# A graph network in four passes on one core: passes without GpSimd's drain, 27 units gathered ahead, rows four ticks behind edges, older scatters

## The chip, the core and the metric

The kernel runs on one core of a Trainium2 chip. The metric is the device time of one execution in microseconds (us), the median of several runs.

The five engines of a core run side by side and meet through semaphores: TensorE (PE; its weight loads are PEld in the profile), VectorE (DVE), ScalarE (ACT), GpSimd (POOL) and SyncE (SP). SP, ACT and POOL also issue DMAs. The same 16 DMA engines move the data of all three.

## What is computed

There are 50,000 nodes with 96 features and 25,000 edges, sorted by `dst`. Both layers gather the features of each edge's source node, sum messages over the edges of each target node and pass the result through small matrices. Cut to what matters:

```python
h = relu(layernorm(x))
# layer 0: two SAGE convolutions
#   mean over the edges of h[src] by dst, @ Wl.T + bl + h @ Wr.T; relu between
x = x + conv2(relu(conv1(h)))
h = relu(layernorm(x))
# layer 1
e = concat(h[src], edge_attr)
m = gelu(e @ mW1 + mb1) @ mW2 + mb2
g = sigmoid(gelu(e @ gW1 + gb1) @ gW2 + gb2)
agg = segment_sum(m * g, dst)
u = gelu(concat(h, agg) @ uW1 + ub1) @ uW2 + ub2
out = x + layernorm(h + u) * ln_g + ln_b
```

## The kernel before, in words

**Two kinds of work.** The nodes' rows are cut into 49 steps of 1,024 rows (`STEPS`; 128 partitions, 8 rows each), the edges into 49 units of 512 edges (`UNITS`; four tiles of 128, `Q` = 4). Rows are loaded and stored by plain DMAs that SP issues. The edges' source rows are gathered by indirect DMAs that POOL issues, four for a unit, one for each tile (`gather`, L457), and the sums over each target node are scattered by four more (`scatter`, L462).

**Four passes** over DRAM tables follow one another (`run`, L105 to 112). Each is a block in which every engine has its own instruction stream; behind it POOL clears the pass's semaphores (L110) and all engines meet in a barrier (L111). Pass 1 normalizes, does convolution 1 and writes `first`; pass 2 does convolution 2 and writes `second`; pass 3 does the edge network, writes the aggregate to `third`, and for the rows writes `both` and `before`; pass 4 joins them into `out` and has no edges. Ahead of the passes a first block (L231) loads indices and weights, and a second one (L328) would sort the edges, and does nothing for sorted input.

**The order in a pass is written by hand.** `ticks(count, (lag, part), ...)` makes an engine run, in tick t, each part on unit t - lag, in the order listed. VectorE's order is the function `step`, which gets the unit numbers by lag from `at_lags`. In pass 3 rows and edges share VectorE's small statistics: `bn`, `total`, `var_eps`, `rstd` and `shift` have 8 columns for the rows and 4 for the edges, and one chain of about 15 small instructions (`moments`, `guess_root`, `improve`, `shift_by`) works on all 12 in each tick.

**POOL's order.** In pass 1, `put(u)` (the scatter of unit u) is preceded by gathers until `max(AHEAD + u // 2, u + 10)` units are fetched. The first `TAIL_UNITS` = 28 units go to 14 slots in the end of `same`, which holds the masks and is not filled there yet, the rest to six slots. `fetch(u)` from unit 14 on waits for the messages of the unit that had the slot. `put(0)` waits until all 25 fills of `first` have landed (`s_filled1`; SP issues two of them in a tick, at L229), as the scatter overwrites filled rows. `put(u)` waits for `result` (VectorE, L663). VectorE's `finish(u)` waits until unit u - 8 is scattered (eight `sums` slots). In pass 2 POOL's tick is fetch(t), put(t - 5), with four slots each for gathered rows and sums; in pass 3 it is fetch(t), put(t - 8), with four slots of gathered rows (`fetch(u)` waits for `normed_done`, ACT L1296) and three of sums. In pass 3 the result of unit u comes in VectorE's tick u + 6 (`copy_sums`, L1242). TensorE computes it in `weigh` (L1412), which shares the PSUM bank `OUT` with the rows' `multiply_rows` (L1442).

**The end of a pass.** POOL waits until all its scatters have landed. Then comes the end of the block, where each engine runs a DRAIN, then the semaphores' clearing with a DRAIN of POOL's own, then the barrier.

Of the kernel before, what the change touches and what calls it, by code (L numbers as in the profile page):

```python
# [5 lines left out]
INT32 = mybir.dt.int32  # L6
# [45 lines left out]
AHEAD = 20  # L52
ROW_SCRATCH = 100
TAIL_SLOTS = 14
TAIL_UNITS = 28
# [34 lines left out]
def gnn_kernel(nc, x, src, dst, edge_attr, Wl1t, bl1, Wr1t, Wl2t, bl2, Wr2t, mW1, mb1, mW2, mb2, gW1, gb1, gW2, gb2,  # L90
               uW1, ub1, uW2, ub2, ln_g, ln_b, out):
    ctx = ExitStack()
    with ctx:
# [128 lines left out]
        WEIGHT_LOADS = 21  # L222

# [7 lines left out]
        with nc.Block() as block:  # L231
            @block.sync
            def _(sp):
# [5 lines left out]
                sp.dma_start(fill2[:, :], bl2.broadcast_to([FILL_LINES, D])).then_inc(s_fill_rows, 16)  # L239
                sp.wait_ge(s_line, 16)  # L240

            @block.scalar
            def _(act):
                loads = [(wr1[:, :], Wr1t), (wl1[0:D, 0:D], Wl1t), (wl1[D:W, 0:D], bl1),
                         (wr2[:, :], Wr2t), (wl2[0:D, :], Wl2t), (wl2[D:W, :], bl2),
                         (mw1[:, :], mW1), (gw1[:, :], gW1), (mb1c[:, :], mb1), (gb1c[:, :], gb1),
                         (mw2[0:D, :], mW2), (mw2[D:W, :], mb2), (gw2[0:D, :], gW2), (gw2[D:W, :], gb2),
                         (uw1n[0:D, :], uW1[0:D, :]), (uw1e[:, :], uW1[D:2 * D, :]), (uw1n[D:W, :], ub1),
                         (uw2[0:D, :], uW2), (uw2[D:W, :], ub2),
                         (lng[:, :], ln_g.broadcast_to([P, D])), (lnb[:, :], ln_b.broadcast_to([P, D]))]  # L250
                assert len(loads) == WEIGHT_LOADS
# [76 lines left out]
        with nc.Block() as block:  # L328
# [153 lines left out]
        def refine(part, s, t, steps, before, to):  # L482

            dve = nc.vector
            y, a, v = guess[:, s, 0:t], factor[:, s, 0:t], var_eps[:, s, 0:t]
# [6 lines left out]
            if part == 2:  # L492
                return nc.vector.scalar_tensor_tensor(out=to[:, s, 0:t], in0=a, scalar=1.5, in1=y, op0=ALU.add,
                                                      op1=ALU.mult)

        def first_pass():
# [13 lines left out]
            assert (TAIL_UNITS + 6) * Q * P < EP - TAIL_SLOTS * Q * D and TAIL_UNITS % TAIL_SLOTS == 0  # L510
# [36 lines left out]
            with nc.Block() as block:  # L547
# [292 lines left out]
        def second_pass():  # L840
# [27 lines left out]
            with nc.Block() as block:  # L868
# [38 lines left out]
                def _(pool):  # L907
# [13 lines left out]
                    ticks(UNITS, (0, fetch), (5, put))  # L921
# [135 lines left out]
        def third_pass():  # L1057
# [49 lines left out]
            with nc.Block() as block:  # L1107
                @block.sync
                def _(sp):
# [32 lines left out]
                    ticks(UNITS, (3, keep), (0, load), (0, load_attr), (4, store))  # L1142
# [6 lines left out]
                def _(pool):  # L1149
# [12 lines left out]
                    ticks(UNITS, (0, fetch), (8, put))  # L1162
# [4 lines left out]
                def _(dve):  # L1167
# [10 lines left out]
                    def stats(u):  # L1178
                        dve.wait_ge(edge_added, u + 1)
                        for k in range(Q):  # L1180
                            at = k * 2 * D
                            nc.vector.bn_stats(bn[:, u % 2, T + k, :], edge_rows[:, u % 4, at:at + D])
# [8 lines left out]
                    def stats_of_rows(n):  # L1191
                        p = lines(n)
                        dve.wait_ge(rows_added, n + 1)
                        for k in range(T):
                            at = k * 2 * D
                            last = nc.vector.bn_stats(bn[0:p, n % 2, k, :], in_rows[0:p, n % 3, at:at + D])
                        last.then_inc(stats_done, 1)

                    def guess_root(u):

                        s = u % 2
                        dve.wait_ge(moment_steps, 4 * u + 4)
                        nc.vector.tensor_scalar(guess[:, s, :].bitcast(INT32), var_eps[:, s, :].bitcast(INT32),
                                                -0.5, ROOT_MAGIC, ALU.mult, ALU.add).then_inc(root_steps, 1)

                    def improve(u, round, part):
                        s = u % 2
                        if u >= 2 and round == 2 and part == 2:
                            dve.wait_ge(normed_done, u - 1)
                            dve.wait_ge(rows_normed, 2 * (u - 1))  # L1210
                        last = refine(part, s, T + Q, root_steps, ROOT_STEPS * u + 1 + 3 * round,
                                      rstd if round == 2 else guess)
# [3 lines left out]
                    def shift_by(u):  # L1216
                        s = u % 2
                        dve.wait_ge(rstd_done, u + 1)
                        nc.vector.scalar_tensor_tensor(out=shift[:, s, :], in0=total[:, s, :], scalar=-0.5,
                                                       in1=rstd[:, s, :], op0=ALU.mult,  # L1220
# [23 lines left out]
                    def step(new, gated, summing, finished):  # L1244
                        t = T + Q
# [15 lines left out]
                        if new is not None:  # L1261
                            dve.wait_ge(stats_done, new + 1)
                            moments(0, new % 2, t, moment_steps, 4 * new, total, var_eps)
                            moments(1, new % 2, t, moment_steps, 4 * new, total, var_eps)
                        if summing is not None:
                            carry(summing, 2, summed, through, carried)
                        if new is not None:
                            moments(2, new % 2, t, moment_steps, 4 * new, total, var_eps).then_inc(moment_steps, 1)
                        if finished is not None:
                            copy_sums(finished)  # L1270
                        if new is not None:
                            guess_root(new)
                            improve(new, 0, 0)
                        if summing is not None:
                            carry(summing, 3, summed, through, carried)
                        if new is not None:
                            improve(new, 0, 1)
                            improve(new, 0, 2)
                            for part in range(3):
                                improve(new, 1, part)  # L1280
                            for part in range(3):
                                improve(new, 2, part)
                            shift_by(new)

                    at_lags(UNITS, (0, 4, 5, 6), step)

                @block.scalar
                def _(act):
# [63 lines left out]

                    ticks(UNITS, (1, normalize), (2, lambda n: copy_rows(n, 0)), (2, gelus),
                          (1, lambda n: normalize_rows(n, 0)), (1, copy_cols), (1, lambda n: normalize_rows(n, 1)),
                          (3, tanh), (2, lambda n: copy_rows(n, 1)), (1, copy_row_cols))

                @block.tensor
                def _(pe):
                    def turn(u):
# [3 lines left out]
                        if u >= 1:  # L1363
                            pe.wait_ge(cols_done, u)
                            pe.wait_ge(rows_cols, 2 * u)
# [39 lines left out]
                    def weigh(u):  # L1405
# [4 lines left out]
                        pe.wait_ge(rows_copied, min(2 * (u + 4) + 1, 2 * STEPS))  # L1410
# [5 lines left out]
                    def turn_rows(n):  # L1416
                        p, s = lines(n), n % 3
                        for h in range(2):
# [3 lines left out]
                            if h == 1:  # L1422
                                pe.wait_ge(cols_done, n + 1)
# [6 lines left out]
                    def multiply_rows(n, h):  # L1430
# [4 lines left out]
                        if n >= 5 and h == 0:  # L1435
# [302 lines left out]
```

## Time and profile before

| | |
|---|---|
| median of 3 runs | 1975.77 us (1972.66 to 1981.26) |
| the profiled execution | 1977.26 us |
| its span, first to last instruction | 1975.7 us |
| POOL busy | 1289.2 us, 65% |
| TensorE matmuls, weight loads | 1510.4 us (76%), 1208.5 us (61%) |
| VectorE, ScalarE | 1098.5 us (56%), 1009.4 us (51%) |
| granted TensorE clock, mean | 0.872 |
| moved by DMA | 464 MB, 235 GB/s |

Busy matmuls are modelled, so their share is no measure of how near TensorE is to its peak. A gap between two instructions of an engine is put down to what ended it; "issue" means that nothing in the profile held it.

### The profile page before, as it was taken

Reading aid. Unit: us, or ns where it says so; the run is one execution under the profiler, and the core shown is the slowest. Engines: PE = TensorE matmul, PEld = TensorE weight load, DVE = VectorE, ACT = ScalarE, POOL = GpSimd, SP = SyncE. Lnnn points to the kernel's source line nnn. Section 1 sums busy time; section 2 is a strip of 40 time slices with the busy share of each in tenths; the row PEclk is TensorE's granted clock in tenths of the full one; section 3 lists DMA queues with packets and bytes.
Section 4 is the critical chain, followed back from the end, with each engine's and each line's share of the span. In section 5 each row is a group of like instructions: output and inputs, shape, how many; then the busy total and the mean of one; then the engine's idle time right before and its main releaser. Section 6 shows DMA issues by size and latency. Waiting matters only on the chain. (4 is left out here: it accounts for less than half of the span.)

```text
span 1975.7 us, 30510 instructions
## 1 busy us (share of the span) xinstructions
PE 1510.4 (76%) x9094; PEld 1208.5 (61%) x9094; DVE 1098.5 (56%) x4722; ACT 1009.4 (51%) x2550; POOL 1289.2 (65%) x1239
## 2 busy tenths in 40 slices
PE   2677886677737778776876599988999985888886
PEld 1566665565626666565655377877777773666664
DVE  3546754555403322332332577777777743888887
ACT  2556765566502222222221388787777742555554
POOL 5736777777757777777777547777777752333333
PEclk8778987878968888888888799899899987999997
DMA  8999986754339999967664578778777746999994
GB/s 239 264 247 282 276 227 178 198 145 130 99 132 298 293 296 311 282 208 213 208 202 108 170 253 285 255 255 263 238 249 245 256 133 225 318 319 319 318 320 142
DMA packets 371978, 464.19 MB, mean 235 GB/s; under 512 B 258292, under 2 KB 284148, under 8 KB 371752
## 3 DMA queue, kind: packets, MB, share of 16 engines
q1 hardware_dynamic: 326012, 381.39, 63.3%
q0 software_dynamic: 43904, 77.15, 13.5%
q10 hardware_dynamic: 1900, 3.71, 0.6%
q8 instruction: 75, 1.23, 0.3%
q14 instruction: 87, 0.71, 0.1%
HBM read 260.42 MB, written 205.01 MB: 236 GB/s over the span
## 5 line engine op out<-in xcount | busy, mean ns | idle before, releaser
L431 PE MATMUL psum<-ones,ident 128*128 128x512 f32 x468 | 227.2, 628 | 89.6 <-PEq L111 35.0
L462 POOL DMA_INDIRECT first<-work,half_i x196 | 194.9, 994 | 93.5 <-issue 58.5
L1525 POOL TENSOR_TENSOR rstd<-var_eps,minus_half 128x8 f32<-128x8 f32 x49 | 112.3, 2292 | 213.1 <-DVE var_eps L1578 213.1
L462 POOL DMA_INDIRECT third<-work,row_i x196 | 198.4, 1012 | 79.5 <-issue 57.0
L457 POOL DMA_INDIRECT work<-second,src_i x196 | 192.5, 982 | 81.5 <-issue 57.6
L457 POOL DMA_INDIRECT work<-first,src_i x196 | 196.1, 1001 | 70.8 <-issue 59.4
L462 POOL DMA_INDIRECT second<-work,half_i x196 | 196.9, 1005 | 63.4 <-issue 58.5
L937 DVE TENSOR_TENSOR work<-work 128x384 f32<-128x384 f32 x49 | 27.5, 560 | 372.3 <-DMA work<-first,src_i 372.3
L746 ACT ACTIVATE work<-work,shift,rstd 128x96 f32<-128x96 f32 (+1 forms) x392 | 150.2, 455 | 150.0 <-DVE shift L715 150.0
L450 DVE SCALAR_TENSOR_TENSOR aggs<-follows,aggs,psum 97x128 f32<-97x128 uint8 x585 | 198.3, 339 | 1.2
L431 PEld LDWEIGHTS psum<-ones,ident 128*128 128x128 f32 x468 | 89.7, 204 | 178.2 <-issue 123.2
L1643 ACT ACTIVATE same<-psum,shift,rstd 128x96 f32<-128x96 f32 (+1 forms) x392 | 131.6, 442 | 125.2 <-DVE shift L1587 125.2
L1009 PE MATMUL psum<-ident,work 128*96 128x128 f32 (+1 forms) x392 | 72.0, 333 | 115.6 <-DVE work L931 113.9
L793 PE MATMUL psum<-ident,work 128*96 128x128 f32 (+1 forms) x392 | 67.8, 311 | 110.5 <-ACT work L746 110.5
L1307 ACT ACTIVATE work<-work,shift,rstd 128x96 f32<-128x96 f32 (+1 forms) x392 | 150.2, 458 | 0.0
L457 POOL DMA_INDIRECT same<-in_x,src_i x112 | 111.1, 992 | 49.1 <-issue 48.5
L1024 PEld LDWEIGHTS psum<-wr,work 96*128 96x128 f32 (+1 forms) x784 | 120.5, 220 | 35.6 <-issue 17.9
L1009 PEld LDWEIGHTS psum<-ident,work 128*96 128x96 f32 (+1 forms) x392 | 50.4, 149 | 136.0 <-DVE work L931 129.8
L793 PEld LDWEIGHTS psum<-ident,work 128*96 128x96 f32 (+1 forms) x392 | 46.9, 141 | 137.0 <-ACT work L746 126.3
L993 ACT ACTIVATE work<-psum 128x384 f32<-128x384 f32 (+1 forms) x98 | 46.8, 490 | 159.1 <-PE psum L1024 103.7
L1442 PE MATMUL psum<-uw1n,work 97*128 97x96 f32 (+1 forms) x784 | 113.1, 290 | 15.1 <-ACT work L1319 11.9
L1679 PEld LDWEIGHTS psum<-uw,work 97*128 97x128 f32 (+1 forms) x784 | 104.8, 195 | 27.3 <-issue 2.6
(128 smaller groups left out, 3907.0 us busy)
## 6 DMA issues: line engine op xcount, KB each, us to landing
work<-in_x SPq DMA_DIRECT2D x96, 384.0 KB
work<-first SPq DMA_DIRECT2D x48, 768.0 KB
work<-second SPq DMA_DIRECT2D x48, 768.0 KB
both<-work SPq DMA_DIRECT2D x48, 768.0 KB
same<-both SPq DMA_DIRECT2D x48, 768.0 KB
first<-fill SPq DMA_DIRECT2D x25, 750.0 KB
second<-fill SPq DMA_DIRECT2D x25, 750.0 KB
third<-zeros SPq DMA_DIRECT2D x25, 750.0 KB, 14.1
```

Of the source, the lines that this page charges most:

```text
L431: nc.tensor.matmul(by_tile(bank(7, 512)), ident[:, :], ones[:, :].rearrange("p (a i) -> p a i", a=1).broadcast_to([P, Q, P]), start=True, ...
L450: nc.vector.scalar_tensor_tensor(out=aggs[0:W, s, k * P:(k + 1) * P], in0=follows[0:W, u * Q + k, :], scalar=before, in1=bank(4 + s, 512)[ ...
L457: pool.indirect_dma_start(to[:, k, :], None, table, at).then_inc(done, 16)
L462: pool.indirect_dma_start(table, at, of[:, k, :], None).then_inc(done, 16)
L746: last = nc.scalar.activation(normed[0:p, s, k * D:(k + 1) * D], x_rows[0:p, s4, k * D:(k + 1) * D], ACT.Relu, bias=shift[0:p, s, k:k + 1] ...
L793: last = nc.tensor.transpose(bank(v % 2, 512)[0:D, k * P:k * P + p], normed[0:p, s, (h * H + k) * D:(h * H + k + 1) * D], ident[0:p, 0:p])
L1009: last = nc.tensor.transpose(bank(v % 2, 512)[0:D, k * P:k * P + p], in_rows[0:p, s, at:at + D], ident[0:p, 0:p])
L1024: last = nc.tensor.matmul(bank(2 + h, 512)[0:p, k * D:(k + 1) * D], cols[0:D, v % 4, k * P:k * P + p], wr2[:, :], start=False, stop=k == H ...
L1307: last = nc.scalar.activation(in_rows[0:p, n % 3, at + D:at + 2 * D], in_rows[0:p, n % 3, at:at + D], ACT.Relu, bias=shift[0:p, s, k:k + 1 ...
L1442: last = nc.tensor.matmul(bank(OUT, 512)[0:p, k * D:(k + 1) * D], row_cols[0:W, h, k * P:k * P + p], uw1n[:, :], start=True, stop=True)
L1525: pool.tensor_tensor(rstd2[:, s, :], var_eps2[:, s, :], minus_half[:, :], ALU.pow)\
L1643: last = nc.scalar.activation(result_rows[0:p, s4, t * D:(t + 1) * D], bank(OUT + (2 * n + h) % OUTS, H * D)[0:p, k * D:(k + 1) * D], ACT. ...
```

## The change

- The blocks of the set-up and of all passes end without GpSimd's DRAIN (`no_gpsimd_drain=True`), and the barrier behind each pass is of semaphores alone (`sem_only=True`). `clear_and_free_semaphores` at L110 stays.
- Ten of the 21 weight loads are issued by SP instead of ACT.
- Pass 1: `AHEAD` is 27 instead of 20, with 16 tail slots instead of 14 and 32 tail units instead of 28.
- Pass 2: POOL's tick is fetch(t), put(t - 7). Pass 3: fetch(t), put(t - 9).
- Pass 3: all that belongs to the rows runs four ticks later on every engine (`ROWS_BEHIND` = 4), in the same order within a tick. In ticks 0 to 3 the small chain works on the edges' 4 columns alone, in ticks 49 to 52 on the rows' 8 alone. The waits are renumbered to match.

```diff
-AHEAD = 20
+AHEAD = 27
 ROW_SCRATCH = 100
-TAIL_SLOTS = 14
-TAIL_UNITS = 28
+ROWS_BEHIND = 4
+TAIL_SLOTS = 16
+TAIL_UNITS = 32
...
-            nc.all_engine_barrier()
+            nc.all_engine_barrier(sem_only=True)
...
+        LOADS_OF_ACT = 11
...
-        with nc.Block() as block:
+        with nc.Block(no_gpsimd_drain=True) as block:
...
+                sp.wait_ge(s_const, 1)
+                for dest, source in loads[LOADS_OF_ACT:]:
+                    sp.dma_start(dest, source).then_inc(s_weights, 16)
                 sp.wait_ge(s_line, 16)
...
-                for dest, source in loads:
+                for dest, source in loads[:LOADS_OF_ACT]:
                     act.dma_start(dest, source).then_inc(s_weights, 16)
...
-                    ticks(UNITS, (0, fetch), (5, put))
+                    ticks(UNITS, (0, fetch), (7, put))
...
-                    ticks(UNITS, (3, keep), (0, load), (0, load_attr), (4, store))
+                    ticks(UNITS, (3 + ROWS_BEHIND, keep), (ROWS_BEHIND, load), (0, load_attr), (4 + ROWS_BEHIND, store))
...
-                    ticks(UNITS, (0, fetch), (8, put))
+                    ticks(UNITS, (0, fetch), (9, put))
...
+                            last = nc.vector.bn_stats(bn[0:p, (n + ROWS_BEHIND) % 2, k, :], in_rows[0:p, n % 3, at:at + D])
+                        return last
...
+                    def columns(t):
+                        return (0 if t >= ROWS_BEHIND else T), (T + Q if t < UNITS else T)
...
+                    def improve(t, round, part):
+                        lo, hi = columns(t)
+                        if t >= 2 and round == 2 and part == 2:
+                            dve.wait_ge(normed_done, min(t - 1, UNITS))
+                            if t - 1 > ROWS_BEHIND:
+                                dve.wait_ge(rows_normed, 2 * (t - 1 - ROWS_BEHIND))
...
-                    def step(new, gated, summing, finished):
-                        t = T + Q
+                    def step(t, new, rows, gated, summing, finished):
+                        counted = new is not None or rows is not None
                         if gated is not None:
                             gates(gated)
                         if new is not None:
                             add_edges(new)
                         if gated is not None:
                             gate_messages(gated)
+                        if rows is not None:
+                            add_rows(rows)
                         if new is not None:
-                            add_rows(new)
-                            stats(new)
+                            last = stats(new)
                         if summing is not None:
                             carry(summing, 0, summed, through, carried)
-                        if new is not None:
-                            stats_of_rows(new)
+                        if rows is not None:
+                            last = stats_of_rows(rows)
+                        if counted:
+                            last.then_inc(stats_done, 1)
...
-                    at_lags(UNITS, (0, 4, 5, 6), step)
+                                improve(t, 2, part)
+                            shift_by(t)
+
+                    def number(t, lag):
+                        return t - lag if 0 <= t - lag < UNITS else None
+
+                    for t in range(UNITS + 6):
+                        step(t, number(t, 0), number(t, ROWS_BEHIND), number(t, 4), number(t, 5), number(t, 6))
...
-                        s, p = n % 2, lines(n)
-                        act.wait_ge(shift_done, n + 1)
+                        s, p = (n + ROWS_BEHIND) % 2, lines(n)
+                        act.wait_ge(shift_done, n + ROWS_BEHIND + 1)
...
-                    ticks(UNITS, (1, normalize), (2, lambda n: copy_rows(n, 0)), (2, gelus),
-                          (1, lambda n: normalize_rows(n, 0)), (1, copy_cols), (1, lambda n: normalize_rows(n, 1)),
-                          (3, tanh), (2, lambda n: copy_rows(n, 1)), (1, copy_row_cols))
+                    behind = ROWS_BEHIND
+                    ticks(UNITS, (1, normalize), (2 + behind, lambda n: copy_rows(n, 0)), (2, gelus),
+                          (1 + behind, lambda n: normalize_rows(n, 0)), (1, copy_cols),
+                          (1 + behind, lambda n: normalize_rows(n, 1)), (3, tanh),
+                          (2 + behind, lambda n: copy_rows(n, 1)), (1 + behind, copy_row_cols))
...
-                        pe.wait_ge(rows_copied, min(2 * (u + 4) + 1, 2 * STEPS))
+                        if u + 4 >= ROWS_BEHIND:
+                            pe.wait_ge(rows_copied, min(2 * (u + 4 - ROWS_BEHIND) + 1, 2 * STEPS))
...
-                        if n >= 5 and h == 0:
-                            pe.wait_ge(result, n - 4)
-                        if n >= 4 and h == 1:
-                            pe.wait_ge(result, n - 3)
+                        weighed = min(n + ROWS_BEHIND - 4 + h, UNITS)
+                        if weighed > 0:
+                            pe.wait_ge(result, weighed)
...
-                    ticks(UNITS, (2, lambda n: multiply_rows(n, 0)), (2, hide), (3, message), (1, turn), (6, weigh), (4, aggregate),
-                          (2, lambda n: multiply_rows(n, 1)), (1, turn_rows))
+                    behind = ROWS_BEHIND
+                    ticks(UNITS, (2 + behind, lambda n: multiply_rows(n, 0)), (2, hide), (3, message), (1, turn),
+                          (6, weigh), (4, aggregate), (2 + behind, lambda n: multiply_rows(n, 1)),
+                          (1 + behind, turn_rows))
```

The `Block` edit stands once here for six places. `guess_root`, `moments`, `improve` and `shift_by` take the tick instead of the unit and work on the columns that `columns(t)` gives; the rest of `step` is changed likewise.

## Rows read from the trace of the kernel before

**Rows 1.** The page: busy us (share of the span) xinstructions of each engine.
```profile
PE 1510.4 (76%) x9094; PEld 1208.5 (61%) x9094; DVE 1098.5 (56%) x4722; ACT 1009.4 (51%) x2550; POOL 1289.2 (65%) x1239
```

**Rows 2.** Waits of POOL: waited for: us in total, times, longest; last line 1096 to 1165.4.
```profile
POOL first L462 <- DMA first<-fill: 34.1, 1, 34.1
...
POOL third L462 <- DVE work L1242: 22.1, 8, 8.9
...
POOL second L462 <- DVE work L945: 4.3, 2, 4.0
...
POOL work L457 <- ACT work L1296: 16.3, 4, 5.4
```

**Rows 3.** POOL's timeline, pass 1: start, us, engine line, op, count [idle before <-releaser].
```profile
18.59 1.19 POOL L457 DMA_INDIRECT same<-in_x,src_i  x1 [15.29 <-issue]
...
119.63 0.94 POOL L457 DMA_INDIRECT same<-in_x,src_i  x1 [0.30 <-issue]
154.70 1.07 POOL L462 DMA_INDIRECT first<-work,half_i  x1 [34.13 <-DMA first<-fill]
...
561.49 0.96 POOL L462 DMA_INDIRECT first<-work,half_i  x1 [0.30 <-issue]
573.82 0.99 POOL L457 DMA_INDIRECT work<-first,src_i  x1 [11.37 <-POOLq L111]
```

**Rows 4.** By stretch: us, PE, PEld, DVE, ACT, POOL busy (x), PEclk, DMA share, GB/s.
```profile
118.60:154.70 36.10, 30.27 (x159) 24.70 (x160) 20.68 (x121) 19.84 (x53) 1.67 (x3) 0.76 0.97 244
```

**Rows 5.** Timelines of SP's queue (first line) and ACT's queue at the start.
```profile
3.66 0.42 SPq L239 DMA_DIRECT2D fill<-in_bl  x1
...
6.51 0.31 ACTq L254 DMA_DIRECT2D mw<-in_mb  x1
...
10.24 0.59 ACTq L255 DMA_DIRECT2D attr_sorted<-in_edge_attr  x1
```

**Rows 6.** Lines L547, L868, L1107, L110: ns min/median/max, first and last start.
```profile
L547 POOLq COMPARE_BRANCH  x1: 38/38/38, 563.7 to 563.7; - x1
L547 POOLq DRAIN  x1: 8224/8224/8224, 563.9 to 563.9; - x1
...
L868 POOLq DRAIN  x1: 3969/3969/3969, 1091.0 to 1091.0; - x1
...
L1107 POOLq DRAIN  x1: 4953/4953/4953, 1642.8 to 1642.8; - x1
...
L110 POOLq DRAIN  x4: 105/116/147, 572.3 to 1975.0; - x4
```

**Rows 7.** Timelines of ACT and of DVE in pass 1.
```profile
145.05 1.53 ACT L758 ACTIVATE msgs<-same,shift,rstd 128x96 f32<-128x96 f32 x4
...
164.26 0.56 DVE L663 TENSOR_TENSOR work<-psum,inv_deg 128x384 f32<-128x384 f32 x1 [5.06 <-DMA first<-work,half_i]
```

**Rows 8.** Timelines of POOL and of DVE in pass 3.
```profile
1096.51 0.99 POOL L457 DMA_INDIRECT work<-second,src_i  x1 [6.90 <-POOLq L111]
...
1165.30 0.99 POOL L462 DMA_INDIRECT third<-work,row_i  x1 [8.91 <-DVE work L1242]
...
1579.71 0.99 POOL L457 DMA_INDIRECT work<-second,src_i  x1 [0.30 <-issue]
...
1640.45 0.97 POOL L462 DMA_INDIRECT third<-work,row_i  x1 [0.30 <-issue]
...
1589.16 0.56 DVE L1175 TENSOR_TENSOR work<-work 128x384 f32<-128x384 f32 x1 [3.90 <-DMA work<-second,src_i]
...
1596.48 0.56 DVE L1242 COPY work<-psum 128x384 f32<-128x384 f32 x1 [2.22 <-PE psum L1412]
...
1627.49 0.56 DVE L1242 COPY work<-psum 128x384 f32<-128x384 f32 x1 [2.08 <-DMA third<-work,row_i]
```

**Rows 9.** ACT's timeline in pass 3: the first instruction of two following ticks.
```profile
1158.34 1.54 ACT L1296 ACTIVATE work<-work,shift,rstd 128x96 f32<-128x96 f32 x4
...
1167.16 1.53 ACT L1296 ACTIVATE work<-work,shift,rstd 128x96 f32<-128x96 f32 x4
```

More of the change, by code:

```diff
@@ L222, in gnn_kernel @@
         WEIGHT_LOADS = 21
+        LOADS_OF_ACT = 11
+        loads = [(wr1[:, :], Wr1t), (wl1[0:D, 0:D], Wl1t), (wl1[D:W, 0:D], bl1),
+                 (wr2[:, :], Wr2t), (wl2[0:D, :], Wl2t), (wl2[D:W, :], bl2),
+                 (mw1[:, :], mW1), (gw1[:, :], gW1), (mb1c[:, :], mb1), (gb1c[:, :], gb1),
+                 (mw2[0:D, :], mW2), (mw2[D:W, :], mb2), (gw2[0:D, :], gW2), (gw2[D:W, :], gb2),
+                 (uw1n[0:D, :], uW1[0:D, :]), (uw1e[:, :], uW1[D:2 * D, :]), (uw1n[D:W, :], ub1),
+                 (uw2[0:D, :], uW2), (uw2[D:W, :], ub2),
+                 (lng[:, :], ln_g.broadcast_to([P, D])), (lnb[:, :], ln_b.broadcast_to([P, D]))]
+        assert len(loads) == WEIGHT_LOADS
         def fill_half(engine, c, table, rows, done):
@@ L326, in gnn_kernel @@
         limit_base = scr[2]
-        with nc.Block() as block:
+        with nc.Block(no_gpsimd_drain=True) as block:
             @block.gpsimd
@@ L545, in first_pass @@
             result = sem("a_result")
-            with nc.Block() as block:
+            with nc.Block(no_gpsimd_drain=True) as block:
                 @block.sync
@@ L866, in second_pass @@
             result = sem("b_result")
-            with nc.Block() as block:
+            with nc.Block(no_gpsimd_drain=True) as block:
                 @block.sync
@@ L1105, in third_pass @@
             ROOT_STEPS = 9
-            with nc.Block() as block:
+            with nc.Block(no_gpsimd_drain=True) as block:
                 @block.sync
@@ L1213, in improve, with shift_by @@
                         if part == 2:
                             last.then_inc(rstd_done if round == 2 else root_steps, 1)
[L1216 to L1220, printed above, removed]
+                    def shift_by(t):
+                        s, b = t % 2, slice(*columns(t))
+                        dve.wait_ge(rstd_done, t + 1)
+                        nc.vector.scalar_tensor_tensor(out=shift[:, s, b], in0=total[:, s, b], scalar=-0.5,
+                                                       in1=rstd[:, s, b], op0=ALU.mult,
@@ L1259, in step @@
+                        if counted:
+                            last.then_inc(stats_done, 1)
                         if summing is not None:
                             carry(summing, 1, summed, through, carried)
[L1261 to L1264, printed above, removed]
+                        if counted:
+                            dve.wait_ge(stats_done, t + 1)
+                            moments_of(0, t)
+                            moments_of(1, t)
@@ L1265, in step @@
                         if summing is not None:
                             carry(summing, 2, summed, through, carried)
-                        if new is not None:
-                            moments(2, new % 2, t, moment_steps, 4 * new, total, var_eps).then_inc(moment_steps, 1)
+                        if counted:
+                            moments_of(2, t).then_inc(moment_steps, 1)
                         if finished is not None:
                             copy_sums(finished)
-                        if new is not None:
-                            guess_root(new)
-                            improve(new, 0, 0)
+                        if counted:
+                            guess_root(t)
+                            improve(t, 0, 0)
@@ L1274, in step @@
                         if summing is not None:
                             carry(summing, 3, summed, through, carried)
-                        if new is not None:
-                            improve(new, 0, 1)
-                            improve(new, 0, 2)
+                        if counted:
+                            improve(t, 0, 1)
+                            improve(t, 0, 2)
                             for part in range(3):
-                                improve(new, 1, part)
+                                improve(t, 1, part)
@@ L1485, in fourth_pass @@
             TURN, OUT = 0, 2
-            with nc.Block() as block:
+            with nc.Block(no_gpsimd_drain=True) as block:
                 @block.sync
```

50 lines of the change are left out of this document (19 added, 31 removed).

## The prediction

> **What bounds the kernel now.** I read the page's busy times first: GpSimd (POOL) is busy 65% of the span [rows 1], although in passes 1 to 3 it does little but issue 6 x 196 = 1,176 indirect DMAs. Then its timeline. Passes 1 to 3 are one nearly unbroken row of gathers and scatters, 0.97 us each with 0.30 us to the next, and what breaks it is short: the reader should see 34.13 us ahead of the first scatter, and 11.37 us between the last scatter of pass 1 and the first gather of pass 2 [rows 3]. So until 1641.4 us (the end of the last scatter [rows 8]) the end is set by the number of POOL's DMAs times their spacing, plus POOL's waits, plus what lies between the passes. Pass 4 (the remaining 334 us) is not touched by the edits. The waits of POOL, summed, are the list of what can be won [rows 2]: 34.1 for the fills of `first`; 22.1 in eight waits for pass 3's results, of which the longest, 8.9, is the first put's; 4.3 for pass 2's results; 16.3 in four waits at the front of pass 3 for `normed_done` of ScalarE (ACT). The ends of the passes do not stand in that list, as they are the sequencer's: GpSimd's DRAIN of 8.2, 4.0 and 5.0 us at L547, L868 and L1107 [rows 6].
>
> **The weight loads (start).** ACT's queue issues 21 weight loads and the attribute copy and ends at 10.24 + 0.59 = 10.8 us; SP's last fill-row load starts at 3.66 and takes 0.42 by the like rows [rows 5]. Ten loads move from ACT to SP: in the trace they are the stretch from 6.51 to 10.24, 3.7 us [rows 5]. SP then ends at about 4.1 + 3.7 = 7.8, ACT at 7.1, and the block's barrier comes 3.0 us sooner. In the new place the loads stand ahead of SP's wait for `s_line`, whose transfer was issued before them. What follows starts with row fills that keep the DMA engines full, so all of it moves by 3.0 us. Bounds: 0 if issuing on two queues at once halves the speed of each, 3.0 otherwise; I take **-3.0**, as single issues of 0.3 to 0.6 us show no crowding.
>
> **Gathering 27 units ahead (pass 1).** The 20 units, 80 gathers, take 18.59 to 120.6 us, 1.274 us each, and then POOL stands until 154.70, when the 25 fills have landed [rows 3]. 28 more gathers last 28 x 1.274 = 35.7 us and fit that hole. They carry 28 x 48 KB = 1.38 MB into a stretch in which the DMA engines are at 0.97 of their time with 244 GB/s [rows 4], so they push the fills back by at most 1.38 MB / 244 GB/s = 5.6 us. With the start's 3.0 us, the first put is at 154.7 - 3.0 + 5.6 = 157.3. POOL has its 27 units out by 15.6 + 108 x 1.274 = 153.2, so what is late next is still the fills, by 4 us. The new tail slots (16 for 14) make `fetch(26)` wait for 11 units of messages; in the trace the eleventh unit's messages are written by 146.6 (ACT L758) [rows 7], the gather is due at 148: no wait, or 1 or 2 us inside the slack of 4. After the first put there are 88 gathers and 196 scatters instead of 116 and 196. The 312 take 154.70 to 562.45, 1.307 us each [rows 3]. 28 fewer are 36.6 us. Pass 1 then ends at 562.5 + 2.6 - 36.6 = 528.5: **-31** beside the start's 3. Can the compute follow? In the trace VectorE waits at 164.26 for a scatter (eight `sums` slots: unit u needs unit u-8 scattered) [rows 7], so it runs in step with the puts, 8 units ahead. Everything that it follows moves together, and its last gather is issued 28 gathers sooner. Bounds: -36 (the gathers cost the fills nothing) to -24 (the fills lose twice the bytes' time, as 384-byte rows may be dear, and POOL waits a little for slots).
>
> The Trainium skill (Trainium Kernel Development and Optimization, Key Constraints) says that DMAs issued from SP, ACT and POOL all run on the same 16 DMA engines and interleave, so that issuing from several engines saves only issue time. That speaks against the gathers ahead: they aren't free under a full set of engines. The DMA share of 0.97 agrees; by the rule the 5.6 us is paid in full, which is the value I took, and without it the sum would be 5.6 us lower.
>
> **Scatter distance 7 in pass 2.** The first put follows fetch 7 instead of fetch 5, when its result has been there for some 6 us; POOL's wait of 3.95 us, all but 0.3 of the 4.3 in the list, goes [rows 2]. The count of DMAs is the same, and the two more units of puts after the last gather are issue-bound as they are now. What is added: VectorE's `finish(u)` needs the scatter of u-4, which is now issued right behind fetch u+3. In pass 1 a unit's scatter was free for VectorE 9.6 us after its first issue (154.70 to 164.26) [rows 3, 7]; the next gather is not there for longer, so this hides in VectorE's waits for gathers. **-3.7**, bounds -4 to +2.
>
> **Rows four ticks behind, distance 9 (pass 3).** Front: ticks 0 to 3 have no rows. ACT repeats a tick in 8.82 us when nothing holds it (1158.34 to 1167.16) [rows 9]; four normalizations take 1.54 of it [rows 9]; the rows have eight, 3.1 us, and four copies of about half a microsecond besides. Without them I estimate a tick at 4 to 5 us, which is POOL's pace of four gathers. So the fetches 4 to 7 no longer wait, and the first put, now behind fetch 9, is due at 1096.5 + 40 x 1.25 = 1146.5 by issue and at about 1151.5 by its result (tick 4 at 1125, two ticks of 9, and 7 into tick 6). POOL's waits ahead of it are then 5 us instead of 16.3 + 8.9 - 5 x 0.3 = 23.7 [rows 2]. Steady stretch: fetch 48 starts at 1579.71, after 352 DMAs, (483.2 - 23.7) / 352 = 1.305 us each [rows 8]. A unit of eight is 10.4 us against the 8.8 us of compute: POOL stays the bound. With distance 9 only 348 stand ahead of fetch 48: it starts 454.2 + 5 = 459.2 us into the pass instead of 483.2. Tail: from fetch 48 to the end of the last scatter it is now 61.7 us; edges arrive at 1589.16 (+9.5), result 42 at +17, result 48 at 1627.49 + 0.56 (+48) [rows 8]. After the change the ticks 49 to 52 carry rows. Tick 49 keeps the full 8.8, then the edge work thins out (estimated 7.3, 5.7, 5.5 and 5.5, by taking ACT's pieces of the edges away): result 48 comes about 48 us after the edges, not 39, so at +57.5, and the end at +63 to +69; I take 65. Pass 3 is 459.2 + 65 = 524.2 instead of 544.9: **-20**, bounds -24 (the tail stays at 62) to -12 (every tail tick 8.8, front waits 10). The relative order within a tick, and on SP's queue of `keep`, `load`, `load_attr` and `store`, stays; only the row loads enter four ticks later, when the queue is emptier. `copy_sums` needs a scatter issued 5.1 us behind fetch u+6 and landed 9.6 later, 14.7; it runs 16.8 behind that fetch (1596.48 against 1579.71): close, but a late tick is caught up within the 1.6 us per unit and the four units ahead.
>
> **The drains.** The edit removes the DRAIN at the block's end. Behind it, in the same sequencer and before the barrier that releases the next pass, stands another DRAIN, that of `clear_and_free_semaphores` at L110; it took 0.12 us right behind one of 4 to 8 [rows 6]. At 563.7, when the sequencer left its last wait for `scattered` [rows 6], all scatters had landed, so the 8.2 us is something left in GpSimd itself, and whoever drains first pays. A bound from below is 17.1 us saved (8.2 + 4.0 + 5.0), from above nothing. I take **0**: L110 inherits it.
>
> The Trainium skill (Perfetto Trace Analysis, DMA Instruction — SWDGE (GPSIMD)) says the recorded end of such a DMA is the last descriptor written, and that the DSP completes the instruction later. That fits a remainder that any DRAIN would wait for; by it nothing is saved, otherwise 17 us.
>
> **The sum.** -3.0 - 31 - 3.7 - 20 + 0 = -57.7. The profiled execution took 1977.3 us with a span of 1975.7; the median of the runs is 1975.8, so the span stands for it. 1975.8 - 57.7 = **1918**.
>
> **The rivals.** *The drains are saved as written:* all terms and 17.1 more, 1901. For it: their whole length lies between passes, with nothing in flight; against it: the second DRAIN. *The rows' shift is a swap:* what pass 3 wins at the front it pays at the tail (four ticks of 8.8, results at a compute pace while POOL waits); pass 3 gives 5 instead of 20, and the fills cost 6 more: 1939. For it, POOL waits for results in the tail already. *Slower:* pass 3's compute tick grows past POOL's unit, as `copy_sums` stands behind the scatter issued only just before, or the row loads come late behind `keep`. The price is 45 units times the excess over 10.4 us. It decides above 10.4 us a tick, and is slower than before from about 11.9; at 12 it is 1918 + 72 = 1990. Against it: 1.6 us of slack per unit, and stages that recover. *Nothing is gained:* pass 1's fills are late by as much as was hoped for and pass 3's tail eats its front: 1972.
>
> **Chances.** Forecast 0.52, drains saved 0.30, swap 0.10, slower 0.04, nothing 0.04. The forecast's own range is 1905 to 1932 from its bounds. To hold 8 in 10 the range takes in the saved drains with their own low bound (1896) and reaches up to 1935. Measurement tells about 0.5%, 10 us, from no change: faster by more 0.92, within 0.04, slower 0.04.
>
> **What would show it.** Start: first gather at 15.6. Pass 1: POOL idle ahead of the first put about 4 us, the put at 157, last scatter at 528; if the put is after 165, the fills lost more. Pass ends: a DRAIN of 4 to 8 us at L110 (if 0.1, the rival). Pass 2: no wait for L945. Pass 3: first put 55 us after the first gather, fetch 48 at 459, end at 524. VectorE waiting for `third<-work` through the middle of pass 3, or POOL waiting for ACT there, would be the slow rival.

## The result

The changed kernel takes 1898.03 us (median of 4 runs, 1894.84 to 1901.16), the kernel before 1976.87 us in its runs beside it. The ratio is 0.9608, 95% interval 0.9585 to 0.9631: faster by 79 us by the medians. The forecast was 1918 with a range of 1896 to 1935. The time lies 20 us under the forecast, 2 us inside the low end and 3 us from the 1901 of the rival "the drains are saved as written".

The profiled execution took 1898.89 us with a span of 1897.3 us. The page of the changed kernel gives busy us (share of the span) xinstructions of each engine.

```profile
PE 1506.4 (79%) x9094; PEld 1199.2 (63%) x9094; DVE 1109.9 (58%) x4786; ACT 1003.8 (53%) x2550; POOL 1291.2 (68%) x1239
```

GpSimd (POOL) has the same 1,239 instructions as in [rows 1] and 2 us more of busy time; what has gone is the time between them. The list of its waits in the changed kernel (us in total, times, longest) answers to [rows 2]:

```profile
POOL third L467 <- DVE work L1257: 12.7, 9, 3.4
POOL work L462 <- POOLq L112: 5.9, 2, 3.1
POOL work L462 <- ACT work L1318: 1.2, 4, 0.3
...
POOL second L467 <- DVE work L950: 0.9, 3, 0.3
```

The 34.1 us for the fills do not stand in it any more, pass 2's 4.3 are 0.9, and of pass 3's 22.1 and 16.3 there remain 12.7 and 1.2. The two ends of passes that a gather follows together cost 5.9 us. POOL's timeline (start, us) gives the places, to be held against [rows 3] and [rows 8]:

```profile
17.24 1.19 POOL L462 DMA_INDIRECT same<-in_x,src_i  x1 [13.94 <-issue]
...
156.10 1.00 POOL L467 DMA_INDIRECT first<-work,half_i  x1 [0.30 <-issue]
...
526.32 0.97 POOL L467 DMA_INDIRECT first<-work,half_i  x1 [0.30 <-issue]
530.34 0.99 POOL L462 DMA_INDIRECT work<-first,src_i  x1 [3.05 <-POOLq L112]
...
1042.01 0.96 POOL L467 DMA_INDIRECT second<-work,half_i  x1 [0.30 <-issue]
1045.79 0.99 POOL L462 DMA_INDIRECT work<-second,src_i  x1 [2.81 <-POOLq L112]
...
1097.06 1.00 POOL L467 DMA_INDIRECT third<-work,row_i  x1 [0.30 <-issue]
...
1501.78 1.04 POOL L462 DMA_INDIRECT work<-second,src_i  x1 [0.30 <-issue]
...
1567.10 0.97 POOL L467 DMA_INDIRECT third<-work,row_i  x1 [0.30 <-issue]
```

The first thing to see is that the first scatters of passes 1 and 3 (156.10 and 1097.06) follow a gather at the usual 0.30 us. From 17.24 us to the end of the last gathers of pass 3 nothing but the two ends of passes interrupts POOL by more than 0.8 us. The spans compared, stretch by stretch:

| stretch | before | after | difference | forecast |
|---|---|---|---|---|
| start, pass 1, to the end of its last scatter | 562.5 | 527.3 | -35.2 | -34 |
| to the first gather of pass 2 | 11.4 | 3.1 | -8.3 | 0 |
| pass 2, first gather to end of last scatter | 515.8 | 512.6 | -3.2 | -3.7 |
| to the first gather of pass 3 | 6.9 | 2.8 | -4.1 | 0 |
| pass 3, the same | 544.9 | 522.3 | -22.6 | -20 |
| from there to the end | 334.3 | 329.2 | -5.0 | 0 |
| sum | 1975.7 | 1897.3 | -78.4 | -57.7 |

What stands at the end of a pass now is the semaphore clearing, L110 before and L111 after the change (its columns as in [rows 6]):

```profile
L111 POOLq DRAIN  x4: 90/106/155, 528.9 to 1896.7; - x4
L111 POOLq EVENT_SEMAPHORE_RANGE_CLEAR  x4: 178/232/353, 529.1 to 1896.9; - x4
```

Its DRAIN is now the first behind a pass's indirect DMAs, and takes 0.16 us at the most, which is what it took behind the long one in [rows 6]. It inherited nothing.

### The profile page after: what moved, and what is told of

The parts are those of the page before. It is cut to its first block and busy times, and to the rows that moved or that the text cites. A ratio compares the mean times of both kernels' runs of the same rounds, so it can differ in the third digit from the quotient of the medians.

```text
span 1897.3 us, 30588 instructions
## 1 busy us (share of the span) xinstructions
PE 1506.4 (79%) x9094; PEld 1199.2 (63%) x9094; DVE 1109.9 (58%) x4786; ACT 1003.8 (53%) x2550; POOL 1291.2 (68%) x1239
## 5 line engine op out<-in xcount | busy, mean ns | idle before, releaser
L436 PE MATMUL psum<-ones,ident 128*128 128x512 f32 x468 | 235.0, 646 | 69.7 <-DVE work L1175 25.9
L462 POOL DMA_INDIRECT same<-in_x,src_i x128 | 127.1, 993 | 52.7 <-issue 52.0
L1029 PEld LDWEIGHTS psum<-wr,work 96*128 96x128 f32 (+1 forms) x784 | 124.6, 226 | 35.9 <-issue 18.6
L1467 PEld LDWEIGHTS psum<-uw1n,work 97*128 97x128 f32 (+1 forms) x784 | 102.4, 204 | 47.4 <-issue 23.8
L1014 PE MATMUL psum<-ident,work 128*96 128x128 f32 (+1 forms) x392 | 65.1, 311 | 78.3 <-DVE work L936 77.0
L798 PE MATMUL psum<-ident,work 128*96 128x128 f32 (+1 forms) x392 | 63.1, 297 | 74.9 <-ACT work L751 74.9
L1029 PE MATMUL psum<-wr,work 96*128 96x96 f32 (+1 forms) x784 | 119.5, 304 | 0.0
```

What stands on the lines that cost most here:

```text
L436: nc.tensor.matmul(by_tile(bank(7, 512)), ident[:, :], ones[:, :].rearrange("p (a i) -> p a i", a=1).broadcast_to([P, Q, P]), start=True, ...
L462: pool.indirect_dma_start(to[:, k, :], None, table, at).then_inc(done, 16)
L1014: last = nc.tensor.transpose(bank(v % 2, 512)[0:D, k * P:k * P + p], in_rows[0:p, s, at:at + D], ident[0:p, 0:p])
L1029: last = nc.tensor.matmul(bank(2 + h, 512)[0:p, k * D:(k + 1) * D], cols[0:D, v % 4, k * P:k * P + p], wr2[:, :], start=False, stop=k == H ...
L1467: last = nc.tensor.matmul(bank(OUT, 512)[0:p, k * D:(k + 1) * D], row_cols[0:W, h, k * P:k * P + p], uw1n[:, :], start=True, stop=True)
```

## The experiments

Twelve kernels were run. Each is told against the changed kernel (1898, ratio 0.9608) or the one before, whose median was between 1971.7 and 1976.9 us in the different series, so a difference of under some 5 us between two series says little. Where a kernel ran once, its trace carries the reading and the time is told beside it.

**The drains back.** The four passes' blocks end with GpSimd's DRAIN again:

```diff
-            with nc.Block(no_gpsimd_drain=True) as block:
+            with nc.Block() as block:
```

> The changed kernel with the DRAIN of GpSimd back at the end of the four passes' blocks; the barrier stays one of semaphores. Theory (the price belongs to this DRAIN and vanishes with it): DRAINs of about 8, 4 and 5 us come back at the ends of passes 1 to 3, and the time is 1898 + 17 = 1915. Rival (pass ends got shorter through the semaphore-only barrier, or the length of a DRAIN was an accident of that one execution): within 5 us of 1898, or other lengths.

Measured: 1915.45 us, ratio 0.9713 (0.9695 to 0.9731). The lines of the three blocks' ends:

```profile
L552 POOLq DRAIN  x1: 6605/6605/6605, 528.9 to 528.9; - x1
...
L873 POOLq DRAIN  x1: 4636/4636/4636, 1051.3 to 1051.3; - x1
...
L1112 POOLq DRAIN  x1: 5276/5276/5276, 1576.5 to 1576.5; - x1
```

They sum to 16.5 us and the time rose by 17.4. From a pass's last scatter to the next gather it takes 9.69 and 7.50 us, against 3.05 and 2.81 in the changed kernel. So the DRAIN costs what its row says, all of it on the path, and the semaphore-only barrier is not what saved it. The time is the expected one; the lengths, 6.6, 4.6 and 5.3 us, are not the 8, 4 and 5 of [rows 6], which is taken up at the end.

**The full barrier back.** A plain DRAIN of GpSimd stands behind the clearing's:

```diff
-            nc.all_engine_barrier(sem_only=True)
+            nc.all_engine_barrier()
```

> The changed kernel with the full barrier behind each pass, so that a plain DRAIN of GpSimd follows the one of the semaphore clearing; the blocks still end without one. Theory A (a plain DRAIN behind indirect DMAs costs what it costs wherever it stands, and only the clearing's DRAIN is cheap): the DRAIN in the barrier takes 8, 4 and 5 us instead of 0.03, time 1915. Theory B (the clearing's DRAIN of 0.1 us has done all that there is to do): 0.03 us each, time 1898.

Measured: 1899.46 us, ratio 0.9626 (0.9604 to 0.9649), no difference from the changed kernel. The barrier's line:

```profile
L112 POOLq DRAIN  x4: 40/42/52, 533.2 to 1897.7; - x4
```

Theory B held: a plain DRAIN half a us behind the clearing takes 0.04 to 0.05 us.

**A plain DRAIN ahead of the clearing.**

```diff
             part(*args)
+            nc.gpsimd.drain()
             nc.clear_and_free_semaphores(of_stage)
```

> The changed kernel with one plain DRAIN of GpSimd put behind each block and its meeting of the engines, just ahead of the semaphore clearing's DRAIN. Theory A (a plain DRAIN that comes first behind the indirect DMAs pays; the clearing's kind never does, and takes the rest away): the new DRAIN takes 4 to 8 us in passes 1 to 3 and the time is 1915. Theory B (only the one inside the block pays, as it comes a little sooner): 0.1 us or less, 1898.

Measured: 1921.84 us in one run. The added DRAIN (L111 here) and the clearing's (L112):

```profile
L111 POOLq DRAIN  x4: 52/4954/6609, 532.8 to 1919.6; - x4
```
```profile
L112 POOLq DRAIN  x4: 95/108/154, 539.5 to 1919.7; - x4
```

Theory A held. The first plain DRAIN behind the indirect DMAs takes 6.61, 4.63 and 5.28 us at the ends of passes 1 to 3, in the block or outside it, and 0.05 us behind pass 4, which has no indirect DMAs. The same DRAIN pays nothing once the clearing has run. So it matters which of the two comes first, and not where it stands. The time is 7 us above the expected 1915: of the 23.8 us over the changed kernel the three DRAINs are 16.5, and passes 1 and 2 ran 3.9 and 2.7 us longer in this run. The last three kernels together settle the step on which the prediction fell. They don't say what in the clearing does it, its DRAIN or the `EVENT_SEMAPHORE_RANGE_CLEAR` behind that, as the plain DRAIN was put ahead of both or behind both.

**The DRAIN in pass 2 alone.** One block of the six is `nc.Block()` again.

> The changed kernel with the DRAIN back at the end of pass 2's block alone. Theory A (its length is work piled up by the indirect DMAs since the last such DRAIN): that of pass 2 takes 8 + 4 = 12 us. Theory B (it depends only on what has just run): about 4 us, time 1902.

Measured: 1906.43 us in one run. The DRAIN:

```profile
L873 POOLq DRAIN  x1: 4643/4643/4643, 1048.6 to 1048.6; - x1
```

It is as long as with a DRAIN in pass 1 (4.636), so theory B held in that nothing piles up over the passes. Of the 8.4 us that this run lies above the median of the changed kernel the DRAIN explains 4.7; pass 1 and 2 were 1.3 and 2.9 us longer in it.

**The drains alone.** The kernel before with `no_gpsimd_drain=True` in all six blocks and the semaphore-only barrier.

> The kernel before with only the drains taken out (all six blocks, and the semaphore-only barrier). Theory: 1976.9 - 17.3 = 1959.6, with 3 us between a pass's last scatter and the next pass's first gather. Rival (it saves only where the rest of the change is there too): within 4 us of 1976.9.

Measured: 1956.66 us against 1972.72 us beside it, ratio 0.992 (0.9903 to 0.9936). That is 16 us, near the expected 17.3, and refutes the rival. POOL's timeline at the end of pass 1, against 11.37 us in [rows 3]:

```profile
568.20 0.99 POOL L457 DMA_INDIRECT work<-first,src_i  x1 [3.05 <-POOLq L111]
```

**The gathers ahead alone.** The kernel before with

```diff
-AHEAD = 20
-TAIL_SLOTS = 14
-TAIL_UNITS = 28
+AHEAD = 27
+TAIL_SLOTS = 16
+TAIL_UNITS = 32
```

> The kernel before with only the 27 units gathered ahead (16 tail slots, 32 tail units). Theory: GpSimd's 34.1 us ahead of the first scatter vanish and nothing else grows, so pass 1 is 33 to 35 us shorter: 1943. By the prediction's sum, with the fills pushed back by 5.6 us and no earlier start, it would be 31: 1946. Rival (the time comes back in pass 1's later waits): 1960 or more.

Measured: 1942.35 us against 1971.7 us beside it, ratio 0.9844 (0.982 to 0.9869), 29 us by the medians and 31 by the ratio. POOL's timeline:

```profile
158.13 1.00 POOL L462 DMA_INDIRECT first<-work,half_i  x1 [0.30 <-issue]
...
529.63 0.97 POOL L462 DMA_INDIRECT first<-work,half_i  x1 [0.30 <-issue]
```

Pass 1 ends at 530.6, 31.9 us sooner than in [rows 3], with no wait ahead of the first put. The time did not come back later in the pass, so the rival is refuted.

**24 units ahead.** The changed kernel with `AHEAD = 24`.

> The changed kernel with 24 units gathered ahead instead of 27, so that GpSimd reaches its first put before the fills have landed and the put shows when they do. By the prediction's term (each gather ahead pushes the fills back by its bytes, 0.2 us) the fills land at 153.5 here, against 151.7 with 20 and 157.3 minus 1.9 with 27. Theory of no cost (GpSimd's gathers take their turn without moving the fills): they land at about 152 to 155, as in the kernel before less its later start, within the 4 us by which the two looks at 20 units differ (154.7, 158.4). If they land at 160 or more, gathers ahead push the fills.

Measured: 1916.99 us in one run.

```profile
139.66 0.94 POOL L462 DMA_INDIRECT same<-in_x,src_i  x1 [0.30 <-issue]
153.44 1.51 POOL L467 DMA_INDIRECT first<-work,half_i  x1 [12.83 <-DMA first<-fill]
...
542.72 0.96 POOL L467 DMA_INDIRECT first<-work,half_i  x1 [0.31 <-issue]
```

Pass 1 ends at 543.7, 16.4 us later than with 27: twelve gathers at 1.307 us [rows 3] are 15.7. That is the price of a hole that is not filled. The fills had landed at 153.44. That is the expected 153.5 (by the prediction's 0.2 us for each gather it would be 154.9), yet it can't tell the term from no cost. With 20 units the landing was seen at 154.70 and, in the kernel with the drains alone, at 158.40, 3.7 us apart. With 27 units POOL waited for it in four of eleven traces, up to 156.3 to 158.0, and in the rest it was there before. The section on the prediction comes back to this.

**Rows in step.** The changed kernel with `ROWS_BEHIND = 0`.

> The changed kernel with the rows' work in step with the edges' (ROWS_BEHIND = 0) and all else as changed, distance 9 too. Theory: pass 3's front waits come back (the first put 65 us after the first gather instead of 51) and its tail is 57 instead of 66 us: pass 3 gets 14 - 9 = 5 us longer and no more, 1903. Rival (the shift is most of pass 3's 22.6 us): 1915 or more.

Measured: 1908.38 us, ratio 0.9668 (0.9641 to 0.9694): 10 us slower than the changed kernel. That is twice the 5 us that were expected, and less than the rival's. POOL's waits from 1046 to 1118 us, the front of pass 3:

```profile
POOL work L462 <- ACT work L1318: 20.4, 4, 5.8
```

The first put comes 70.5 us after the first gather (65 were expected): with distance 9 one more gather stands ahead of it and waits for ScalarE too, 3.8 us. The tail is 56.2 us against 66.3 in the changed kernel's profile and 62.8 to 69.3 in the six others with its pass 3. So the shift saves 19 us at the front and costs some 10 at the tail.

**The old distances.** The changed kernel with 5 in pass 2 and 8 in pass 3.

```diff
-                    ticks(UNITS, (0, fetch), (7, put))
+                    ticks(UNITS, (0, fetch), (5, put))
-                    ticks(UNITS, (0, fetch), (9, put))
+                    ticks(UNITS, (0, fetch), (8, put))
```

> The changed kernel with the old distances of the scatters, 5 in pass 2 and 8 in pass 3. Theory: pass 2 has its 4 us wait ahead of the first put again, and pass 3's tail is longer by one unit of four scatters, 5 us: 1898 + 9 = 1907. Rival (the distances only move waits about): within 3 us of 1898.

Measured: 1905.97 us, ratio 0.967 (0.9638 to 0.9702), 8 us slower. POOL waits ahead of pass 2's first put again:

```profile
POOL second L467 <- DVE work L950: 3.6, 2, 3.3
```

Pass 2 takes 515.2 us instead of 512.6, pass 3 takes 523.7 against 517.8 to 522.4 in seven traces with distance 9. The sum of 9 was near enough, though by the traces its second part can be anything from 1.3 to 5.9 us. The length of pass 2 carries little by itself, as two of the ten traces with distance 7 have 515.3 and 515.6 us too.

**All weight loads on ScalarE.** The changed kernel with `LOADS_OF_ACT = 21`.

> The changed kernel with all 21 weight loads on ScalarE's queue again. The prediction gave the split 3.0 us; the first gather came only 1.35 us sooner than before. Theory A (GpSimd's way to its first gather takes 5 to 7 us of its own, of which part overlaps the loads): first gather at 18.6, last scatter of pass 1 at 527.3 + 1.4. Theory B (something else than the loads moved the start): first gather still at 17.2.

Measured: 1897.53 us in one run.

```profile
18.82 1.19 POOL L462 DMA_INDIRECT same<-in_x,src_i  x1 [15.52 <-issue]
...
525.93 0.97 POOL L467 DMA_INDIRECT first<-work,half_i  x1 [0.30 <-issue]
```

The first gather is 1.6 us later, as theory A has it, but the last scatter of pass 1 ends at 526.9, not at 528.7. Pass 1 from its first gather varied from 508.1 to 514.2 us over the eleven traces with 27 units ahead, so whatever the split is worth is lost in that. Nor does the first gather follow the loads alone: in the kernel with 24 units ahead, which has the split, it came at 18.50.

**Rows two and three ticks behind.** The changed kernel with `ROWS_BEHIND = 2`, and with 3.

> The changed kernel with the rows two ticks behind instead of four. Theory (the shift is a swap with unequal ends: the front's wait for ScalarE goes, the tail pays for the rows' ticks): as POOL has no wait at the front with four, two may be enough; the first put is then 52 to 58 us after the first gather, and the tail from the last gather 60 instead of 63 to 66 us: 1894 to 1898. Rival (the gain is proportional to the shift): 1903, half way to the 1908 of rows in step.

Measured with two: 1901.40 us, ratio 0.963 (0.9611 to 0.9648). POOL's waits from 1048 to 1107 us:

```profile
POOL work L462 <- ACT work L1318: 7.6, 3, 3.8
```

> The changed kernel with the rows three ticks behind. Theory as for two ticks: first put 51 to 54 us after the first gather, tail 62 to 64, 1895 to 1899; rival 1900 or more.

Measured with three: 1898.80 us, ratio 0.9615 (0.9596 to 0.9635). Over the same front the wait is

```profile
POOL work L462 <- ACT work L1318: 1.3, 1, 1.3
```

The first puts come 57.5 and 53.1 us after the first gather and the tails are 60.3 and 63.9 us, all as expected. Pass 3 is 520.6 and 521.8 us, inside the range of the changed kernel's own. The time with two ticks missed: 1901.4 lies above the expected 1898 and nearer to the rival's 1903, although its pass 3 is no longer. The intervals of the ratios for four, three and two ticks overlap, so the three are not told apart; the kernel as changed stands.

## Why the prediction was right, and where it was wrong

**The start (-3.0): mis-sized.** The block's barrier came 3.0 us sooner, as worked out. It shows in ScalarE's first instruction behind it, before and in the changed kernel:

```profile
13.37 1.28 ACT L737 ACT_TABLE_LOAD   x1 [13.37 <-PEq L328]
```
```profile
10.35 1.28 ACT L742 ACT_TABLE_LOAD   x1 [10.35 <-PEq L333]
```

The first gather came only 1.35 us sooner (18.59 to 17.24), and with the loads back on ScalarE pass 1 ended no later. What holds the first gather behind the barrier, 6.5 to 8.2 us in the traces with the split and 5.2 to 5.6 without, was not found. "All of it moves by 3.0 us" was the part that failed. The bound of 0 held.

**The gathers ahead (-31): right in size and mechanism, with the term for the fills wrong.** The experiment with it alone gave 31 us by the ratio and 31.9 in the trace. The mechanism, gathers that fill the hole and then save 1.307 us each, was shown from both sides by 24 and 27 units. The first put came near its forecast by luck. It was due at 157.3, held by fills that the gathers push back by 5.6 us, with POOL out of gathers at 153.2. It came at 156.10 and was held by POOL's own issue: the 108 gathers began 1.6 us later than forecast, took 1.28 us each and ended at 155.8. The 5.6 us did not show. The last of the 25 fills is issued, before and in the changed kernel, at

```profile
147.32 0.57 SPq L229 DMA_DIRECT2D first<-fill  x1
```
```profile
145.32 0.74 SPq L239 DMA_DIRECT2D first<-fill  x1
```

In the four traces without the split it is at 147.3 and 151.1 with 20 units ahead and at 148.3 and 146.2 with 27, so it comes no later for the gathers. Where POOL waited for the fills, it went on 7.3 and 7.4 us behind this issue with 20 units and 8.1 to 8.5 with 24 and 27. That leaves some 1 us of cost, in traces that differ among themselves by more. The Trainium skill (Trainium Kernel Development and Optimization, Key Constraints) says that the DMAs of the three queues run on the same 16 engines. The trace agrees that they were full, with a DMA share of 1.01 from 17.2 to 156 us, and yet the fills did not come later by the time of the gathers' bytes.

**Scatter distance in pass 2 (-3.7): right in its wait, smaller in size.** It is 3.2 in the trace and 2.6 undone in the experiment. Over all traces pass 2 takes 512.0 to 515.6 us in the ten with distance 7 and 515.2 to 516.5 in the four with 5, and the means are 2.3 apart. POOL's wait ahead of the first put, 3.3 to 4.3 us in those four, is gone in all ten. The added wait of VectorE for the scatter issued just before came true and hid as foreseen. The waits of VectorE in the changed kernel:

```profile
DVE work L942 <- DMA work<-first,src_i: 213.4, 41, 30.6
DVE work L950 <- DMA second<-work,half_i: 78.2, 32, 5.2
```

Before, VectorE waited 372.3 us for gathers at this addition and never for a scatter of `second`. Part of the idle time has changed its name, 78 us in 32 waits, at no price.

**Pass 3 (-20): right by its parts, at the upper end in size.** The first put was forecast 55 us after the first gather and came after 51.3; the last unit's gather at 459.2 and came at 456.0; the tail at 65 and came at 66.3. One caution: the profile of before had a long pass 3, 544.9 us, where two further traces of the same code, in the kernels with the drains alone and with the gathers alone, gave 537.6 and 537.2. Against the seven traces of the changed pass 3 (517.8 to 522.4) the gain is 15 to 20 us there. The experiments split it: 10 us for the shift of the rows and 1 to 6 for the distance. In the working, two ticks of 9 and 7 us behind 1125 are 1150 and not the 1151.5 that it gives for the first put's result, which changes little.

**The drains (0): wrong.** The step that failed is "L110 inherits it". The row behind it, 0.12 us for the clearing's DRAIN, was read as that of an engine already emptied. The profile gives both the same name, but the clearing's takes 0.16 us at the most also where it comes first. The runs showed 16.5 us for the plain DRAINs wherever they come first, and next to nothing for a plain one behind the clearing. That is most of the miss: -57.7 and 17 are -75, against -78 in the trace. The Trainium skill (Perfetto Trace Analysis, DMA Instruction — SWDGE (GPSIMD)) says that the DSP completes such an instruction later than its recorded end. I took it as support for a remainder that any DRAIN would wait for. That the time of a plain DRAIN is such a remainder no run here shows, and "any DRAIN" is refuted.

**The rivals.** The swap (pass 3 gives 5) is refuted by the 15 to 20 us that pass 3 gained. The slow one asked for a compute tick above 10.4 us; `copy_sums` did wait for the scatter issued behind fetch u+6, 17.2 us in 8 waits where it had been 2.1 in one, and it was caught up: POOL has no wait over 0.8 us between the front and the tail of pass 3. I gave 0.30 to the rival that came true, whose evidence was one row away from being decisive: two kinds of DRAIN stood side by side and none of the trace showed the second kind first. The range held the result only because it took this rival in: the forecast's own range ended at 1905. Nor do the ends follow from the bounds, which add up to 1909 and 1942, and to 1892 with the drains saved.

## What to carry to other kernels

Where one engine's stream of issues sets the end, the gain is the sum of its holes, and each hole can be priced from a timeline of that engine: fill it with the same engine's later work up to the event that ends it. A shift that empties the front of a pipelined pass is paid in part at its tail; here 19 us were bought for some 10, and shifts of two, three and four ticks could not be told apart. That an instruction took no time behind a long one of the same name is no evidence that it would take the long one's place. The way to know is to put each of them first.

## What the runs showed of the hardware that was not expected

- A plain DRAIN of GpSimd as the first behind a pass of indirect DMAs, all of which had landed, took 4.0 to 8.2 us. The DRAIN of the semaphore clearing took 0.09 to 0.16 us in the same place, and a plain one behind the clearing 0.04 to 0.05 us.
- Its length repeats to a few hundredths of a us for the same order of DMAs and follows that order. In pass 2 it was 3.97 us with distance 5 (the kernel before, twice) and 4.64 with 7 (three kernels), in pass 3 4.95 with 8 (twice) and 5.28 with 9 (twice). In these two passes that is 0.08 us for each further scatter behind the last gather, of which there are 24, 32, 36 and 40. Pass 1 does not fit: it has 40 behind its last gather too, and had 6.6 us in three kernels with 27 units ahead and 8.22 in the one trace with 20. What sets the length was not tried.
- The first gather of the program comes 6.9 us behind the release of the barrier in the changed kernel and 5.2 us in the one before, by ScalarE's first instruction behind it; that of passes 2 and 3 comes within 1 us of the other engines' first.
